# Sixteen small products of a self-attention summed into one band by zero-padded values, and new fixed orders for the full iteration

### Which function is being tuned?

```python
x = hidden_states                                   # (32, 100, 128)
n = ln32(x, ln1_s, ln1_b)
q = n @ Wq1;  k, v = split(n @ Wkv1, 2, axis=-1)
for h in range(16):                                 # 8 columns per head
    p_h = softmax(q_h @ k_h.T * SCALE)              # (100, 100)
    o_h = p_h @ v_h                                 # (100, 8)
x = concat(o_h) @ Wo1 + bo1 + x
# then: cross-attention on ln32(x), feed-forward, and layer L3
```

### Which lines change?

The values of a sample are written into a buffer that was filled once with zeros. It has four blocks j of 160 columns; in block j the 8 columns of head 4j+i begin at column 40i. A window of 32 columns that begins at 32i then holds the values of head 4j+i at its columns 8i to 8i+7 and zeros elsewhere. So the four heads of a block are accumulated as four 32-row products into the same 32 rows and 100 columns of PSUM, where before each head wrote 8 rows of its own into one of 16 places. The result is one tile of 128 rows by 100 columns with the heads in their natural order; one copy takes it out, and one product with the plain weight projects it. A zero-fill of the buffer is added to the start. The lists of places of the full iteration are new for all engines; those of the other iterations stay.

```diff
-        wo1 = sb("wo1", [P, 4, D])
+        wo1 = sb("wo1", [P, D])
...
-        vs = sb("vs", [T, D])
+        vs = sb("vs", [T, 4, 4, 5 * DH])
...
                 nc.vector.memset(pv[:], 0.0)
+                nc.vector.memset(vs[:], 0.0)
...
                     bank_free(pe, "os")
-                    for h in range(H):
-                        g, j = h // 4, h % 4
-                        last = mm(bank("os")[32 * j:32 * j + DH, g * T:(g + 1) * T], vs[:, h * DH:(h + 1) * DH], probT[0:T, h, :],
-                                  start=True, stop=True)
+                    flat = vs[:].rearrange("t a i w -> t (a i w)")
+                    for i in range(4):
+                        for j in range(4):
+                            at = 20 * DH * j + 4 * DH * i
+                            last = mm(bank("os")[32 * j:32 * j + 32, 0:T], flat[:, at:at + 32], probT[0:T, 4 * j + i, :],
+                                      start=(i == 0), stop=(i == 3), skip_group_check=True)
                     last.then_inc(*up("os", 1))
                     yield 88
-                    pe.wait_ge(*nth("os_out", 1))
-                    bank_free(pe, "outs")
-                    for g in range(4):
-                        last = mm(bank("outs")[0:T, 0:D], pv[:, g * T:(g + 1) * T], wo1[:, g, :], start=(g == 0), stop=(g == 3))
-                    last.then_inc(*up("outs", 1))
+                    project("outs", pv[:, 0:T], wo1[:], T, D, *nth("os_out", 1))
...
-                    move("vs", 0, vs[:], bank("vs")[0:T, 0:D])
+                    move("vs", 0, vs[:, :, :, 0:DH], bank("vs")[0:T, 0:D].rearrange("t (a i d) -> t a i d", a=4, i=4))
...
                     yield 87
-                    act.wait_ge(*nth("os", 1))
-                    for j in range(4):
-                        q = slice(32 * j, 32 * j + DH)
-                        last = nc.scalar.activation(pv[q, :], bank("os")[q, 0:4 * T], ACT.Copy)
-                    last.then_inc(*up("os_out", 1))
+                    move("os", 0, pv[:, 0:T], bank("os")[:, 0:T])
```

The new places, of which one list is shown (VectorE, stream cross1, in `loop`):

```diff
             "cross1": (
                 [50, 52, 54, 56, 57, 59, 60, 62, 64, 67.5, 71, 72.8, 74.1, 74.6, 75.9, 76.4, 77.7, 78.5, 89],
-                [48.984, 52.89, 58.725, 65.594, 66.797, 69.303, 70.158, 72.036, 73.064, 77.182, 81.558, 84.979,
-                 88.833, 89.52, 92.505, 93.192, 96.418, 97.105, 106.062]),
+                [49.168, 55.086, 58.777, 65.778, 67.805, 69.488, 70.342, 72.22, 72.905, 77.581, 81.743, 85.163,
+                 88.39, 89.077, 91.868, 92.555, 93.714, 96.641, 105.69]),
```

More of the change, by code:

```diff
@@ L527 @@
                 [0],
-                [0.415]),
+                [1.03]),
             "queries2": (
                 [5],
-                [5.044]),
+                [5.317]),
+            "final": (
+                [0.3, 37],
+                [7.117, 95.643]),
             "prep1": (
                 [0.2, 12, 50, 58],
[L534 to L537, removed]
+                [8.918, 45.584, 49.472, 56.672]),
             "stacks2": (
                 [7, 12.5, 24, 30, 35.5, 47],
-                [9.244, 27.772, 37, 40.6, 43, 46.6]),
+                [9.518, 37.184, 40.784, 44.384, 58.472, 62.072]),
             "maxima2": (
                 [22.55, 36.5, 50.45, 64.4],
-                [27.172, 36.4, 59.8, 76.007]),
+                [27.347, 36.584, 65.672, 74.456]),
             "cross1": (
                 [14],
-                [59.2]),
+                [44.984]),
+            "stacks1": (
+                [77.7, 89.1, 100.5, 111.9],
+                [75.656, 79.256, 90.243, 102.145]),
+            "keys2": (
+                [105],
+                [93.843]),
             "maxima1": (
                 [19.85, 32, 44.15, 56.3],
[L549 to L555, removed]
+                [96.243, 96.843, 98.318, 105.745]),
         },
@@ L662 @@
                 [0, 2, 2.5, 4],
-                [1.016, 2.725, 3.344, 4.477]),
+                [1.016, 2.725, 3.507, 4.75]),
             "final": (
                 [0.05, 0.1, 0.15, 0.2, 2.2, 4.5, 7, 9, 11, 17, 25.5, 29, 36],
-                [1.642, 3.951, 7.524, 9.359, 13.087, 15.247, 16.949, 19.517, 21.707, 24.559, 38.672, 68.874,
-                 69.045]),
+                [1.642, 4.224, 7.797, 9.775, 13.979, 15.512, 17.119, 19.804, 21.994, 24.732, 39.027, 69.058,
+                 69.229]),
             "local": (
@@ L706 @@
                 [3, 5.5, 8, 15, 17, 19, 21, 23, 25, 27, 29, 33.8, 35.8, 37.2, 37.8, 39.2, 39.8, 41.2, 42.5, 60],
[2 rows of a table removed]
+                [4.33, 11.849, 13.457, 22.099, 23.507, 26.462, 27.87, 31.356, 32.764, 35.7, 37.107, 49.273, 56.109,
+                 57.142, 58.175, 60.496, 61.781, 62.814, 64.551, 93.572]),
             "final": (
                 [1.2],
-                [10.09]),
+                [10.506]),
             "prep1": (
                 [13, 47, 49, 51],
-                [36.923, 39.971, 42.876, 54.028]),
+                [15.617, 38.515, 50.306, 53.207]),
             "cross1": (
                 [58, 61, 73, 74.8, 76.6, 78.4],
-                [67.528, 70.888, 93.16, 94.072, 97.21, 98.122]),
+                [68.536, 71.073, 89.182, 92.66, 94.506, 97.433]),
             "keys2": (
                 [99.5, 101.5, 103.5],
-                [79.394, 82.299, 85.201]),
+                [79.578, 82.484, 85.385]),
         },
@@ L2654, in _padded @@
     return out
-def _by_quadrant(w):
-    out = np.zeros((4, P // 4, 4, D), w.dtype)
-    out[:, :DH] = w.reshape(4, 4, DH, D).transpose(1, 2, 0, 3)
-    return out.reshape(P, 4, D)
 def kernel(**inputs):
@@ L2691 @@
         "w1": np.stack([i[f"L1_xattn_W{c}"].T for c in "qkvo"], axis=1),
-        "wq1": i["L2_xattn_Wq1"], "wkv1": i["L2_xattn_Wkv1"], "wo1": _by_quadrant(i["L2_xattn_Wo1"]),
+        "wq1": i["L2_xattn_Wq1"], "wkv1": i["L2_xattn_Wkv1"], "wo1": i["L2_xattn_Wo1"],
         "wq2": i["L2_xattn_Wq2"], "wkv2": i["L2_xattn_Wkv2"], "wo2": i["L2_xattn_Wo2"],
```

### Where does the old version spend its time?

How to read it: one execution, slowest core, us unless ns; L and a number is a source line. 1 busy time by engine, 2 the same in 40 slices (tenths; PEclk the granted TensorE clock), 3 DMA queues, 4 the chain that set the end, 5 groups by cost and what they waited for, 6 DMA issues and landing times.

```text
span 3582.0 us, 116410 instructions
## 1 busy us (share of the span) xinstructions
PE 3381.0 (94%) x44960; PEld 2436.5 (68%) x44960; DVE 3010.9 (84%) x6916; ACT 2620.7 (73%) x5697; POOL 1417.4 (40%) x2028
## 2 busy tenths in 40 slices
PE   5889999999999999999999999999999999999987
PEld 3556777767777767777776777776777777676654
DVE  3678888888888888888888888888888888888863
ACT  2557777877777787777787777778777777777753
POOL 4433443433444343344443344434334444334210
PEclk8889999999999999999999999999999999999997
DMA  3244444543543453444354344444344435434431
GB/s 93 60 99 105 108 111 104 132 109 106 126 97 105 122 125 98 118 109 113 101 133 110 105 126 97 107 120 125 99 117 111 111 101 132 111 104 130 109 81 39
DMA packets 229104, 386.08 MB, mean 108 GB/s; under 512 B 120295, under 2 KB 129241, under 8 KB 228429
## 3 DMA queue, kind: packets, MB, share of 16 engines
q1 hardware_dynamic: 228556, 378.63, 41.3%
HBM read 300.72 MB, written 77.53 MB: 106 GB/s over the span
## 4 chain that ended last, share of the span: by engine, by line
PE 77%; DVE 13%; ACT 6%; issue 2%; POOL 1%; DMA 0%; SPq 0%; DVEq 0%; ACTq 0%; POOLq 0%
PE pv_acc L1705 13%; PE rowmax L1647 13%; PE unit L1688 12%; PE bank_s L1623 5%; DVE mx L2238 4%; PE bank_s L1616 4%; PE bank_l L1767 3%; PE bank_l L1751 3%; PE bank_c L1852 3%; PE bank_s L1955 2%; PE bank_s L1940 2%; ACT prob L2035 2%; ACT rope_b L2051 2%; PE bank_s L1922 2%; PE bank_l L1793 2%
## 5 line engine op out<-in xcount | busy, mean ns | idle before, releaser
L2238 DVE TENSOR_REDUCE mx<-rowmax 128x1 f32<-128x481 f32 (+3 forms) x2496 | 1551.8, 650 | 178.8 <-PE rowmax L1647 165.1
L2035 ACT ACTIVATE prob<-unit 128x400 f32<-128x400 f32 x3072 | 1411.7, 502 | 360.7 <-PE unit L1688 322.1
L1688 PE MATMUL unit<-q_stack,k_stack 128*128 128x200 bf16 x6144 | 881.0, 250 | 58.9 <-ACT prob L2035 46.2
L1647 PE MATMUL rowmax<-khi,q_rows 128*128 128x481 bf16 (+3 forms) x2496 | 842.0, 373 | 14.9 <-DVE mx L2238 10.0
L1688 PEld LDWEIGHTS unit<-q_stack,k_stack 128*128 128x128 bf16 x6144 | 517.6, 98 | 363.6 <-ACT prob L2035 151.0
L1705 PE MATMUL pv_acc<-prob,v_aug 128*9 128x100 f32 x24576 | 624.4, 250 | 2.6 <-ACT prob L2035 2.2
L1705 PEld LDWEIGHTS pv_acc<-prob,v_aug 128*9 128x9 f32 x24576 | 501.7, 91 | 115.1 <-issue 91.5
L1647 PEld LDWEIGHTS rowmax<-khi,q_rows 128*128 128x128 bf16 (+1 forms) x2496 | 240.8, 101 | 230.5 <-DVE mx L2238 121.5
L2509 POOL TENSOR_TENSOR kf<-kf,khi 128x481 f32<-128x481 f32 (+1 forms) x192 | 211.7, 1103 | 242.7 <-ACT kf L1991 230.1
L2051 ACT ACTIVATE rope_b<-bank_l 32x404 f32<-32x404 f32 x512 | 254.8, 498 | 46.4 <-PE bank_l L1751 38.6
L2535 POOL TENSOR_TENSOR wide<-rope_a,rope_b 128x100 f32<-128x100 f32 x256 | 106.2, 415 | 418.7 <-DVE rope_b L2342 411.0
(11 more groups left out here) (197 smaller groups left out, 5812.7 us busy)
## 6 DMA issues: line engine op xcount, KB each, us to landing
k_stack<-k_parts SPq DMA_DIRECT2D x1536, 90.2 KB, 3.3
ctxT<-in_ctxT SPq DMA_DIRECT2D x160, 722.0 KB, 5.3
k_parts<-khi SPq DMA_DIRECT2D x64, 361.0 KB, 3.1
k_parts<-kmid SPq DMA_DIRECT2D x64, 361.0 KB, 4.0
k_parts<-klo SPq DMA_DIRECT2D x64, 361.0 KB, 4.1
ctxN<-in_ctx_main SPq DMA_DIRECT2D x32, 704.0 KB
q_stack<-q_parts SPq DMA_DIRECT2D x768, 12.5 KB
q_stack<-mrow SPq DMA_DIRECT2D x128, 0.8 KB
```

Source lines behind the costliest of these rows:

```text
L1647: mm(rowmax[0:w, (n + L) % 2, 0:cw], flat[:, t * P:t * P + w], kpart[L, "hi"][:, at:at + cw], start=True, stop=True).then_inc(*up(f"max{L} ...
L1688: last = mm(unit[:, u % 2, i * 2 * T:(i + 1) * 2 * T], k_stack[:, p, at:at + P], qs[:, 2 * p * T:2 * (p + 1) * T], start=True, stop=True)
L2035: nc.scalar.activation(prob[ring(L, u)][:], unit[:, u % 2, 0:GROUP * T], ACT.Exp, scale=scale).then_inc(*up(f"prob{L}", 1))
L2238: v.tensor_reduce(mx[L][0:w, t, s:s + 1], rowmax[0:w, (n + L) % 2, 0:K_CUTS[s][1]], AX.X, ALU.max).then_inc(*up(f"max{L}_read", 1))
```

### How fast was the old version?

| what | value |
|---|---|
| median of 3 runs | 3582.31 us |
| profiled execution: its own time, its span | 3584.09 us, 3582.0 us |
| TensorE (PE) busy | 3381.0 us, 94% |
| VectorE (DVE) busy | 3010.9 us, 84% |
| ScalarE (ACT) busy | 2620.7 us, 73% |
| GpSimd (POOL) busy | 1417.4 us, 40% |
| chain that ended last, by engine | PE 77%, DVE 13%, ACT 6%, issue 2%, POOL 1% |
| products into the bank os, line 1867 | 28.1 us busy in 32 samples |
| projection, line 1874 | 33.4 us busy in 32 samples |
| copies out of the bank os, line 2108 | 128 copies, median 494 ns |

### What did the forecast say?

The prediction took TensorE to bound each iteration's body and VectorE's chain to follow at the seam. 0.4 us in each of 32 iterations, 12.8 us, and nothing for new orders gave 3569.5 us, range 3555 to 3583 us.

### What happened to the run time?

Faster: a run takes 0.5% less time than it did.

The kernel after takes 3562.22 us (median of 6 runs, 3561.27 to 3567.62) against 3581.89 us before in the same comparison: 19.7 us less, ratio 0.995 with a 95% interval of 0.9938 to 0.9962. The forecast was 3569.5 us, in a range of 3555 to 3583 us.

A forecast was written before the change was run, and what follows sets the result against it.

The forecast's parts named there:

- What the steps cost: Per sample: projection from 1.04 to 0.39 us, copies from 2.01 to 0.25 us, head products perhaps some hundredths more.
- What held the feed-forward product: At the iteration's end, egate began as the four copies ended; a freed ScalarE moves this product forward some 0.4 us.
- Nothing for the new orders: New orders of the full iteration: no gain by themselves, a few tenths of a us either way in 28 iterations.
- The slower side: New orders add waits on VectorE and TensorE, losing 0.7 us where 0.4 was won: 8.4 us, 3591 us; chance 0.10.
- The size: At the end of each iteration, 0.4 us gained in each of 32 iterations, 12.8 us in all.
- The limit: TensorE bounds each iteration's body, busy 84.31 of 85 us; VectorE is fuller in the next iteration's first 16 us.

### Why the prediction came out, and which step of it failed

The forecast was 3569.5 us and the kernel took 3562.22 us, so the direction and the range held. The mechanism held only in part, and the number came out partly by luck: the new steps, to which the forecast gave the whole gain, took 3580.5 us without the new orders, which it had put at nothing.

**The main cause.** At the end of each iteration TensorE does a small transposition of maxima, the projection and the feed-forward product, in this order. The last needs its input hid from VectorE, and hid needs egate from ScalarE. Before, VectorE made hid behind mrow (the transposed maxima, copied out of PSUM), and mrow waited for that transposition; the long projection (1.04 us) ran in the shadow of this chain. The change shortens the projection to 0.38 us and, by its new orders, puts hid ahead of mrow. Only both together let the feed-forward product, and with it the chain into the next iteration, start much earlier. From the start of the head products it began after 4.14 us before, with the short projection alone and with the single copy alone, after 4.03 us with the pair alone turned, and after 3.66 us with the pair turned and all new steps. With the new steps and the old orders the kernel took 3580.5 us, and TensorE waited 0.60 us for hid. With the new orders and the old steps it took 3613.7 us, since TensorE waited 1.01 us for the four copies. With only this pair turned back in the finished kernel it took 3580.72 us and the wait of 0.60 us was there again, against 3562.22 us. The pair and the new steps are needed but are not enough: with them and the rest of the orders as before it took 3579.18 us, since falls of TensorE's clock spent what was won.

**What the steps cost.** Right: the projection was put at 0.39 us a sample and measures 12.3/32 = 0.38 us; the copy was put at 0.25 us and takes 0.24; the head products were to lose some hundredths and lost (28.6 - 28.1)/32 = 0.02 us.

**What held the feed-forward product.** This step failed. The prediction read that hid came late because egate on ScalarE began right where the four copies had ended, and that a freed ScalarE would move the product forward by 0.4 us. The two times did meet, but the copies weren't the last thing that hid waited for. With one copy in place of four (it leaves 12 of 16 heads out) and nothing else changed the kernel took 3582.74 us against 3582.47 us before; with all the new steps, egate was ready 0.64 us before hid began. hid stood behind mrow in VectorE's order. The copies come next in line: in the kernel before with only the pair turned, hid waited 0.46 us for egate, which began as the four copies ended, and the long projection kept TensorE as well, so the time stayed at 3581.54 us. The row for mrow, which starts 0.20 us ahead of hid after a wait of 0.41 us for the transposition, was in the trace of before. By the Trainium skill, "TensorE: Matmul & The Clock Gate", section "Architectural detail: the array is 16× 32×32, not 1× 128×128", VectorE and ScalarE are strict FIFO: they start instructions in the order in which they were issued. The trace of the new steps with the old orders agrees: hid had its inputs for 0.64 us and started behind an mrow that waited 0.41 us.

**Nothing for the new orders.** This step failed as well, and it masked the first miss. The orders were taken as a spread of a few tenths of a us either way; in fact they are a condition of the gain, 3580.5 us without them and 3562.22 us with them. The slower side was judged by them losing 0.7 us in an iteration; alone they lost 106.82 - 105.80 = 1.02 us, but with the shorter steps that wait doesn't exist.

**The size.** 0.4 us an iteration in 32 iterations gave 12.8 us. Measured: 105.80 - 104.97 = 0.83 us in full iterations at full clock, 28 x 0.83 = 23.2 us, less 7.0 us for seven falls of TensorE's clock, 16.1 us in the full iterations. Of the 0.83 us, the turned pair with the new steps brings 0.44 (a full iteration of 105.36 us), and the rest comes only with the new orders of the body: with all changes of order at the seam (the end of an iteration) but the old order in the rest, the body, 105.30 us remain. That kernel took 3578.47 us, so the body's orders are a third condition of the net gain. They also go with fewer falls of the clock (7 of 28 iterations against 15). Which of their moves does either isn't settled, though most of the net gain hangs on it. Moving one transposition, on top of the seam's orders, into the gap of TensorE at the start of the iteration (1.05 us, 0.47 us after) left 12 falls and 3578.47 us.

**The limit.** "TensorE bounds the body" is right by its busy time, but the iteration is a cycle through the seam: 20 us less of TensorE's work by a shorter projection alone (it leaves 12 of 16 heads out) gave 3582.37 us, no change.

### What carries over to other kernels?

Where an instruction starts just when another engine has finished something, look also at what stands ahead of it in its own engine's order and what that one waits for; the later of the two decides. When a fixed order was made for the old durations, test the new steps with the old order and the old steps with the new one before giving either the credit: here one gave 3580.5 us, the other 3613.7 us and both together 3562.22 us. After a step is shortened, its successor's waits show at once whether the time was won or has become a wait.

### What did the runs show of the hardware?

A gain of half a us at a seam can be spent again by TensorE's clock. In the kernel after, the granted clock fell in 7 of 28 full iterations. One of them:

```profile
2220.90:2221.90 1.00, 0.53 (x6) 0.30 (x3) 0.86 (x4) 0.95 (x3) 0.00 (x0) 1.00 0.23 31
2221.90:2222.90 1.00, 0.85 (x5) 0.23 (x4) 0.93 (x4) 1.00 (x5) 0.32 (x1) 1.00 0.02 1
2222.90:2223.90 1.00, 0.69 (x4) 0.23 (x4) 0.94 (x3) 0.96 (x4) 0.23 (x1) 1.00 0.85 137
2223.90:2224.90 1.00, 0.92 (x5) 0.85 (x6) 0.60 (x4) 0.39 (x1) 0.00 (x0) 0.64 0.63 191
2224.90:2225.90 1.00, 1.00 (x8) 0.87 (x5) 0.72 (x5) 0.41 (x1) 0.55 (x1) 0.50 0.89 352
2225.90:2226.90 1.00, 0.92 (x6) 0.46 (x5) 0.88 (x4) 0.74 (x3) 0.00 (x0) 0.50 0.27 110
2226.90:2227.90 1.00, 1.00 (x16) 0.42 (x20) 0.96 (x3) 0.93 (x4) 0.00 (x0) 0.65 0.15 28
```

TensorE was busy for 0.53 + 0.85 + 0.69 = 2.07 us of 3, and then ran at 1.2 GHz for some 3 us; the iteration took 1.0 us longer. A neighbour that matches it in the busy time of every engine over the same 3 us kept its clock, and the kernel before kept its own over 3 us with less work at the same place (first two rows: the kernel after, fallen and kept; third row: the kernel before):

```profile
2220.95:2223.95 3.00, 2.03 (x13) 0.70 (x11) 2.71 (x9) 2.91 (x9) 0.55 (x1) 1.00 0.35 55
1906.21:1909.21 3.00, 2.03 (x13) 0.70 (x11) 2.71 (x9) 2.91 (x9) 0.55 (x1) 1.00 0.33 50
```

```profile
1813.80:1816.80 3.00, 1.84 (x14) 0.72 (x11) 2.64 (x8) 2.93 (x8) 0.55 (x1) 1.00 0.48 137
```

So the busy time of that stretch alone doesn't decide it. What the profiles do show is which kernels fall: in one profile each, the six kernels with hid ahead of mrow have 3, 6, 7, 12, 13 and 15 full iterations with a fall, and the five with mrow ahead, the kernel before among them, have none. Why is not shown. The Trainium skill, "TensorE: Matmul & The Clock Gate", section "A second HAM failure mode: psum-queue depth-cycling", tells of short idle times between groups of matmuls that make the clock go to and fro between its two levels. The rows here have such gaps ahead of a fall (0.47, 0.20 and 0.24 us in the iteration shown), but as the same stretch kept its clock in a neighbour, they don't show that the gaps alone are the cause.
